# Weight chunks and cross-attention operands as high and low fp16 parts, with the probabilities normalised on GpSimd

### What is the reference?

```python
def L0_ffn(x):                         # W_base 1024x1024
    base = x @ W_base.T + b_base
    return base + gated_low_rank(x)    # 8 experts of rank 16

def L1_xattn(latents, context):        # 32 heads of 128, 4 kv heads
    hidden = concatenate([context, latents], axis=1)    # 1024 + 64 rows per batch
    q = latents @ Wq                   # 1024 x 4096
    k, v = hidden @ Wk, hidden @ Wv    # 1024 x 512 each
    attn = softmax(q @ k.T / sqrt(128))
    return (attn @ v) @ Wo             # 4096 x 1024

def L1_attn(x):                        # 32 heads of 128, 8 kv heads
    q, k, v = x @ wq.T, x @ wk.T, x @ wv.T   # widths 4096, 1024, 1024
    return (softmax(q @ k.T / sqrt(128)) @ v) @ wo.T

x = x + L0_xattn(ctx, norm(x))         # windowed attention, the first 55% of the time
x = x + L0_attn(norm(x))
x = x + L0_ffn(norm(x))
x = x + L1_xattn(norm(x), ctx)
x = x + L1_attn(norm(x))
x = x + L1_ffn(norm(x))                # a router and a bias, no large weights
```

### What was edited?

All chunks from `base0` on (`SPLIT`) are no longer multiplied in fp32. ScalarE writes 256 times the chunk, rounded to fp16, as its high part, in four parts of 1024 columns; VectorE writes the remainder as the low part over the chunk in its slot. The tokens get high and low parts as well, and TensorE adds three fp16 products (high high, high low, low high) where it had one fp32 product. The results are divided by 256 when they leave PSUM. Queries, keys, values, probabilities and the outputs of both later attentions are split in the same way: ScalarE's copy out of PSUM writes the high part, a new VectorE subtraction the low part. GpSimd splits the context's 32 tiles of keys and values between its other work (three instructions each), and it takes over the normalisation of the cross attention's probabilities from VectorE. `xv`'s two half products (64 rows each) become one of 128 rows.

The core of the diff:

```diff
+SPLIT_FROM = WEIGHTS.index("base0")
+SPLIT = WEIGHTS[SPLIT_FROM:]
+PARTS = 4
+PART = CHUNK // PARTS
+WSCALE = 256.0
...
 # ScalarE
+            def split_high(nm, lo=0, hi=PARTS):
+                s, v = loads[nm]
+                high, _, raw = split_parts(nm)
+                if lo == 0:
+                    act.wait_ge(slot_in[s], v)
+                    if high_free(nm):
+                        act.wait_ge(*high_free(nm))
+                for q in range(lo, hi):
+                    nc.scalar.activation(high[:, q], raw[:, q], ACT.Copy, scale=WSCALE).then_inc(S["wide_hi"], 1)
...
             for i in range(8):
                 proj_out(f"xq{i}", sq[:, 512 * i:512 * i + 512])
                 if i:
-                    turn_out(f"xq{i - 1}", xqT[:, :, 4 * (i - 1):4 * i, :].rearrange("p b h n -> p h b n"))
+                    turn_out(f"xq{i - 1}", xqTs[:, 0, :, 4 * (i - 1):4 * i, :].rearrange("p b h n -> p h b n"))
+                split_high(SPLIT[SPLIT.index("xq0") + i + 2])
...
 # VectorE
+            def split_low(nm, lo=0, hi=PARTS):
+                c = SPLIT.index(nm)
+                high, low, raw = split_parts(nm)
+                for q in range(lo, hi):
+                    dve.wait_ge(S["wide_hi"], PARTS * c + q + 1)
+                    V.scalar_tensor_tensor(low[:, q], raw[:, q], WSCALE, high[:, q], ALU.mult, ALU.subtract)\
+                        .then_inc(S["wide_lo"], 1)
...
             def x_norm(n):
                 k = n % 2
                 dve.wait_ge(S["t_exp"], n + 1)
                 link(V.tensor_tensor(xsum[:, k, 6:7], xsum[:, k, 4:5], xsum[:, k, 5:6], ALU.add))
-                link(V.reciprocal(xsum[:, k, 7:8], xsum[:, k, 6:7]))
-                V.tensor_scalar(xp[:, k, :], xp[:, k, :], xsum[:, k, 7:8], None, ALU.mult).then_inc(S["t_norm"], 1)
+                if n >= 2:
+                    dve.wait_ge(S["t_norm"], n - 1)
+                V.reciprocal(xsum[:, k, 7:8], xsum[:, k, 6:7]).then_inc(S["t_recip"], 1)
...
             for n in range(1, XTILES):
                 x_norm(n)
                 if n + 1 < XTILES:
                     x_max(n + 1)
+                x_probs_low(n)
+                x_low(n - 1)
+                if 8 <= n < 8 + PARTS:
+                    split_low("xo0", n - 8, n - 7)
...
             def groups(lo, hi, mask, scale, outputs=()):
                 group_max(lo, mask, scale)
                 group_max(lo + 1, mask, scale)
                 group_recip(lo)
                 for n in range(lo + 1, hi):
                     group_recip(n)
                     if n + 1 < hi:
                         group_max(n + 1, mask, scale)
+                    if outputs:
+                        if n - 2 >= lo:
+                            group_low(n - 2)
+                        split_low(outputs[n - lo - 1])
...
 # GpSimd
+            def split_kv(lo, hi):
+                for i in range(lo, hi):
+                    raw, low, high = kv_tile(i)
+                    if i:
+                        pool.wait_ge(S["kv_split"], i)
+                    nc.gpsimd.tensor_copy(kv_tmp, raw).then_inc(S["kv_hi"], 1)
+                    pool.wait_ge(S["kv_hi"], i + 1)
+                    nc.gpsimd.tensor_tensor(low, raw, kv_tmp, ALU.subtract).then_inc(S["kv_lo"], 1)
+                    pool.wait_ge(S["kv_lo"], i + 1)
+                    nc.gpsimd.tensor_copy(high, kv_tmp).then_inc(S["kv_split"], 1)
...
+            def x_normalise(n):
+                k = n % 2
+                pool.wait_ge(S["t_recip"], n + 1)
+                nc.gpsimd.tensor_scalar(xp[:, k, :], xp[:, k, :], xsum[:, k, 7:8], None, ALU.mult).then_inc(S["t_norm"], 1)
...
 # TensorE
+            def project_split(nm):
+                bank = bank_for(nm)
+                pe.wait_ge(S["hT_hi"], 2 * norms[0])
+                count = [0]
+                def emit(part, l, w, first):
+                    for k in range(2 * part, 2 * part + 2):
+                        count[0] += 1
+                        mm = nc.tensor.matmul(bank, l[:, k, :], w[:, 512 * (k % 2):512 * (k % 2) + 512],
+                                              start=count[0] == 1, stop=count[0] == 3 * KT)
+                        if count[0] == 3 * KT:
+                            mm.then_inc(S["proj_ps"], 1)
+                split_terms(nm, (hTs[:, 0], hTs[:, 1]), emit)
...
             def x_outputs(n):
...
+                    for i, (l, r) in enumerate(((vh, ph), (vh, pl), (vl, ph))):
+                        mm = nc.tensor.matmul(x_bank[n % 2][:, 0:P], l[:, hb], r, start=(k, i) == (0, 0), stop=(k, i) == (KVT - 1, 2))
```

More of the change, by code:

```diff
@@ L167, in build @@
         shared = spot[0]
-        vlat = place(2 * 512).rearrange("p (b n) -> p b n", b=B)
+        vlat = place(512)
         xp = place(2 * KV).rearrange("p (k n) -> p k n", k=2)
@@ L841, in project_tokens, with split_terms @@
                 mm.then_inc(S["proj_ps"], 1)
+            def split_terms(nm, stationary, emit):
+                c = SPLIT.index(nm)
+                high, low, _ = split_parts(nm)
+                for part in range(PARTS):
+                    pe.wait_ge(S["wide_lo"], PARTS * c + part + 1)
+                    emit(part, stationary[0], high[:, part], True)
+                    emit(part, stationary[0], low[:, part], True)
+                pe.wait_ge(S["hT_lo"], 2 * norms[0])
+                for part in range(PARTS):
+                    emit(part, stationary[1], high[:, part], False)
+            def project_split(nm):
[10 more added lines that the diff above has]
+                split_terms(nm, (hTs[:, 0], hTs[:, 1]), emit)
             def small_product(nm, w, cols):
@@ L896, in group_outputs, with output_split @@
                 mm.then_inc(S["g_pv"], 1)
+            def output_split(names, j):
+                c = SPLIT.index(names[j])
+                high, low, _ = split_parts(names[j])
+                last = j == len(names) - 1
+                for h, k in [(h, k) for h in range(2) for k in range(4)] if last else [(h, k) for k in range(4) for h in range(2)]:
+                    pe.wait_ge(S["wide_lo"], PARTS * c + k + 1)
+                    cols = slice(512 * h, 512 * h + 512)
+                    oh, ol = soTs[:, 0, 4 * j + k, :], soTs[:, 1, 4 * j + k, :]
+                    for i, (l, r) in enumerate(((oh, high[:, k, cols]), (oh, low[:, k, cols]), (ol, high[:, k, cols]))):
+                        mm = nc.tensor.matmul(y_ps[h], l, r, start=(j, k, i) == (0, 0, 0),
+                                              stop=(j, k, i) == (len(names) - 1, 3, 2), skip_group_check=True)
+                    if last and (h, k) == (0, 3):
+                        mm.then_inc(S["y0_ps"], 1)
+                mm.then_inc(S["y_ps"] if last else S["w_used"], 1)
             def output_chunk(names, j, oT):
+                if names[j] in SPLIT:
+                    output_split(names, j)
+                    return
                 w = chunk(pe, names[j])
@@ L949, in _, with emit @@
             for h in range(2):
[L950 to L953, removed]
+                pe.wait_ge(S["hT_hi"], 2 * norms[0])
+                count = [0]
+                def emit(part, l, w, first):
+                    for k in range(2 * part, 2 * part + 2):
+                        count[0] += 1
+                        mm = nc.tensor.matmul(y_ps[h], l[:, k, :], w[:, 512 * (k % 2):512 * (k % 2) + 512],
+                                              start=count[0] == 1, stop=False, skip_group_check=True)
+                        if count[0] == 3 * KT:
+                            mm.then_inc(S["w_used"], 1)
+                split_terms(f"base{h}", (hTs[:, 0], hTs[:, 1]), emit)
             pe.wait_ge(S["gate_ready"], 1)
@@ L987, in x_scores @@
                     pe.wait_ge(S["x_ready"], 2)
[L988 to L991, removed]
+                qh, ql = (xqTs[:, z, b, 8 * h + 2 * g:8 * h + 2 * g + 2, :].rearrange("p h n -> p (h n)") for z in range(2))
+                for i, (l, part) in enumerate(((qh, 1), (qh, 0), (ql, 1))):
+                    for c in range(2):
+                        lo = 1024 * c + 512 * part
+                        mm = nc.tensor.matmul(ps_s[:, n % 2, c], l, keys16[:, h, b, lo:lo + 512], start=i == 0, stop=i == 2,
+                                              skip_group_check=True)
                 mm.then_inc(S["t_s"], 1)
@@ L1267, in groups @@
                     group_turn_out(n)
+                    if n > lo and outputs:
+                        split_high(outputs[n - lo - 1])
                 group_out(hi - 1)
+                if outputs:
+                    split_high(outputs[-1])
             tokens_out(0)
@@ L1287, in _ @@
             tokens_out(2)
+            split_high("xq1")
             for i in range(8):
@@ L1338, in _ @@
                 x_out(n)
+                if 4 <= n < 4 + PARTS:
+                    split_high("xo0", n - 4, n - 3)
+            for i in range(1, 8):
+                split_high(f"xo{i}")
+            split_high("sq0")
```

(1 more changed line is left out.)

244 lines of the change are left out of this document (191 added, 53 removed).

### What does the profiler show before the change?

The page is one execution under the profiler, slowest core; times in us unless marked ns, Lnnn a source line. Parts: engine busy times, 40 slices in busy tenths (PEclk is TensorE's granted clock), DMA queues, the critical chain, the costliest instruction groups (busy, mean ns, idle before and its releaser), DMA issues.

```text
span 1388.6 us, 53899 instructions
## 1 busy us (share of the span) xinstructions
PE 1199.1 (86%) x24161; PEld 774.2 (56%) x24161; DVE 701.3 (51%) x1751; ACT 519.4 (37%) x1110; POOL 382.2 (28%) x382
## 2 busy tenths in 40 slices
PE   3999968788677768888997788899899999899996
PEld 1444434666565557766885344345677774344543
DVE  4588872786777668877996322100444430100202
ACT  0352112455344546665774031011455540011420
POOL 0274722783388327833441000000000000000100
PEclk9999989898888899999999899999999999999997
DMA  9020211001000101020003663675000007777460
GB/s 360 27 97 24 77 52 34 15 14 34 21 34 16 32 20 37 16 63 1 0 0 123 231 243 121 221 280 226 1 1 1 1 1 257 269 288 292 182 242 15
DMA packets 22752, 137.83 MB, mean 99 GB/s; under 512 B 4784, under 2 KB 9776, under 8 KB 15488
## 3 DMA queue, kind: packets, MB, share of 16 engines
q1 hardware_dynamic: 17328, 127.58, 25.2%
q0 software_dynamic: 5328, 8.95, 1.9%
HBM read 130.72 MB, written 5.80 MB: 98 GB/s over the span
## 4 chain that ended last, share of the span: by engine, by line
PE 61%; DVE 14%; issue 11%; POOL 7%; ACT 5%; DMA 1%; DVEq 0%; POOLq 0%; ACTq 0%
PE ps_o L840 7%; PE ps_s L840 7%; PE ps_s L700 6%; PE ps_s L991 4%; PE ps_vh L904 3%; PE ps_s L904 3%; PE ps_pt L710 3%; PE ps_pt L722 3%; POOL sorted_d L429 3%; PE ps_vh L1027 3%; PE ps_o L1027 2%; PE ps_pt L1016 2%; POOL arena L464 2%; DVE arena L1492 2%; PE ps_s L680 2%
## 5 line engine op out<-in xcount | busy, mean ns | idle before, releaser
L700 PE MATMUL ps_s<-wph,arena 64*30 64x64 f16 (+1 forms) x11264 | 166.8, 212 | 11.5 <-issue 10.7
L1165 ACT ACTIVATE arena<-ps_s 128x512 f32<-128x512 f32 x264 | 153.0, 594 | 56.0 <-PE ps_s L700 54.6
L700 PEld LDWEIGHTS ps_s<-wph,arena 64*30 64x30 f16 x11264 | 140.7, 96 | 43.2 <-issue 40.3
L429 POOL DMA_INDIRECT sorted_d<-arena,rowidx x128 | 129.2, 1009 | 33.6 <-issue 32.1
L477 POOL TENSOR_TENSOR small<-small 128x1 f32<-128x1 f32 (+1 forms) x11 | 6.1, 557 | 453.9 <-DVE small L1380 435.8
L464 POOL TENSOR_TENSOR arena<-ring 128x480 f16<-128x480 f32 (+1 forms) x88 | 91.2, 1058 | 99.3 <-DVE arena L1605 90.1
L464 POOL TENSOR_TENSOR arena<-arena 128x480 f16<-128x480 f32 (+1 forms) x88 | 91.7, 1062 | 88.1 <-DVE arena L1605 82.1
L680 PE MATMUL ps_s<-arena 64*30 64x30 f16 x5632 | 68.0, 179 | 35.0 <-issue 25.9
L840 PE MATMUL ps_o<-ring,arena 128*128 128x512 f32 x208 | 94.7, 609 | 0.3 <-ACT arena L1216 0.3
L840 PE MATMUL ps_s<-ring,arena 128*128 128x512 f32 x208 | 92.8, 600 | 0.0
L722 PE MATMUL ps_pt<-arena 128*30 128x64 f32 (+1 forms) x2816 | 84.9, 261 | 6.9 <-issue 5.8
(11 more groups left out here) (339 smaller groups left out, 2057.4 us busy)
## 6 DMA issues: line engine op xcount, KB each, us to landing
ring<-in_wstream SPq DMA_DIRECT2D x50, 2048.0 KB, 7.8
ring<-in_wstream SPq DMA_DIRECT2D x4, 1024.0 KB, 8.0
arena<-keys_d POOLq DMA_DIRECT2D x2, 2048.0 KB, 9.4
arena<-feat_d SPq DMA_DIRECT2D x10, 256.0 KB, 3.7
ring<-feat_d SPq DMA_DIRECT2D x10, 256.0 KB, 5.2
vals<-in_wstream SPq DMA_DIRECT2D x1, 2048.0 KB, 19.3
arena<-in_wstream SPq DMA_DIRECT2D x1, 2048.0 KB, 24.7
sorted_d<-arena,rowidx POOLq DMA_INDIRECT x128, 2.2
```

Source lines behind the costliest of these rows:

```text
L429: pool.indirect_dma_start(out=sorted_d[r], out_offset=bass.IndirectOffsetOnAxis(ap=rowidx[:, col:col + 1], axis=0), in_=fn[:, k, 64 * b:64 ...
L700: mm = nc.tensor.matmul(bank[32 * qd:32 * qd + TROWS, jj * O:(jj + 1) * O], xt[q, par, k, TROWS * a:TROWS * (a + 1)], wph[layer][q, k, hl, :],
L1165: nc.scalar.activation(y_sb[:, u % 2, 512 * i:512 * i + 512], y_bank[i % 2], ACT.Copy, scale=1.0 / WSCALE)\
```

### What were the times without the change?

| what | value |
|---|---|
| median of 3 runs | 1394.39 us (1387.81 to 1394.96) |
| the profiled execution: its time, its span | 1390.45 us, 1388.6 us |
| busy share PE, DVE, ACT, POOL | 86%, 51%, 37%, 28% |
| mean granted TensorE clock | 0.95 of full speed |
| share of PE in the chain that ended last | 61% |
| weight chunk of 2048 KB: issue to landing | 7.8 us, 50 chunks |
| HBM traffic in the first of 40 slices | 360 GB/s at a DMA share of 90% or more |
| stage from 890 to 960 us (query projections): PE busy, traffic | 69.76 of 70 us, 270 GB/s |
| stage from 1020 to 1080 us (cross attention): PE, DVE, ACT busy | 60.00, 29.48, 34.37 of 60 us |

### What did the forecast say?

The prediction took TensorE, busy nearly throughout on fp32 products, to bound the kernel from the FFN on. 1394 us less 41 us on chunks plus 1 us in the tiles gave about 1353 us, between 1326 and 1386.

### Faster or slower?

The edit cost 3.9% of the run time.

| | before | after |
|---|---|---|
| median | 1393.64 us (1387.81 to 1394.96, 4 runs) | 1448.31 us (1440.26 to 1450.93, 4 runs) |
| profiled execution: time, span | 1390.45 us, 1388.6 us | 1450.93 us, 1449.1 us |
| busy share PE, DVE, ACT, POOL | 86%, 51%, 37%, 28% | 78%, 66%, 47%, 41% |
| mean granted TensorE clock | 0.95 | 0.92 |

The ratio is 1.0391, with a 95% interval of 1.0340 to 1.0442: the change makes the kernel slower by about 55 us.

The account below looks back on a forecast made before the run.

Parts of the forecast that it names:

- The ring: Cross-attention tiles: transposes to reciprocal take 3.8 us of a 5.05 us period; normalisation and two handovers must fit 1.3 us.
- its new member: GpSimd's normalisation in the cross-attention tiles: estimated at 1.1 us, so 5.1 us a tile, +1 us in all.
- The forecast's strongest case for a slower kernel: Tiles: normalisation 2.2 us, 6.2 us a tile (+37 us), splits slow last attention a few us: 1397 us; slower, chance 0.10.
- The gain on chunks: Weight chunks from the FFN on, in three fp16 products: 41 us saved over projection, xo and base chunks and xv.
- The two base chunks: FFN stage: claimed to save 3 us.
- both projection stages with `xv`: Projections of cross and last attention: 1.1 us for each of some 20 chunks (22 us), and 8 us for xv, read once.
- the xo chunks: Cross attention's eight output chunks: claimed to save 8 us.
- The step from fp32 to three fp16 products: TensorE's weight chunks: eight fp32 products of about 7.3 us become 24 fp16 products, 5.2 us.
- The forecast's 7.3 us a chunk: TensorE's time before the change for a weight chunk's eight fp32 products, from 13 chunks in 94.7 us.
- the 6.2 us forecast: Time per split chunk, taken because four engines are close: TensorE 5.2 us, VectorE 4.9 plus 0.7 us, ScalarE about as much.
- the transfer rate: Loading a weight chunk: 2.1 MB at 360 GB/s takes 5.8 us.
- In the last attention: Last attention: splits stand in line between the softmax steps on VectorE and ScalarE, so no gain was given.

### Why was the prediction wrong?

The forecast was 1353 us, within 1326 to 1386 us; measured were 1448 us. The main cause is one instruction: GpSimd's normalisation of the cross attention's probabilities takes 3.04 us, and it stands in a ring of steps that each of the 32 tiles must go round; the tiles went from 177.5 to 246.2 us. With this one step put back on VectorE, where it takes 0.79 us, the tiles took 170.7 us and the kernel 1370.2 us, 78 us less, at a ratio of 0.9835 to the kernel before.

**The ring was seen, its new member mis-sized.** The forecast set out that a tile's transposes, copies, exponential and reciprocal take 3.8 us one after the other, that a normalisation with its handovers is added to that, and that 1.3 us would break even. The traces bear this out: with normalisations of 0.79 us (on VectorE), 2.00 us (on GpSimd, as a product of two operands) and 3.04 us (as in the change) the tiles took 4.98, 6.17 and 7.31 us on average, so the rest of the ring is 4.2 to 4.3 us in all three. What failed is the term put into it: "with one streamed operand of 1088 columns I estimate half that rate, 1.1 us". GpSimd's two-operand product was measured at 2.0 ns a column, and I halved it because one operand streams instead of two. The row gave no ground for that: in that product, the normalisation of the last attention, the second operand is itself four values per partition, broadcast along the columns, so it already was the case that I meant to price. And the change does not use that form. The form with a scalar takes 2.8 ns a column, more, not less: 3.04 us in every tile, and 2.97 us with a constant for the scalar, in a kernel that leaves the normalisation out. Against 1.1 us this is 1.9 us too little in each of 32 tiles, about 62 of the 69 us that the stage lost.

**The forecast's strongest case for a slower kernel had the right mechanism and too small a bound.** It named this instruction, at the two-operand rate of 2.2 us, and gave 1397 us. I took that rate for the upper end; it was not one. With the multiplication written as a product of two operands the instruction took 2.00 us and the kernel 1414.8 us, between that kernel and the one with VectorE.

**The gain on chunks, forecast at 41 us, came to 24 us in the stages that it was forecast for, less 8 us lost in the last attention.** The two base chunks were to give 3 us and their stage lost 1.2 us; both projection stages with `xv` were to give 30 us and gave 21 us, of which `xv` alone, whose products took 13.9 us before and 5.2 us after, is 8.7 us; the xo chunks were to give 8 us and their stage gave 4 us. The step from fp32 to three fp16 products is as forecast: 24 products take 5.19 us where a chunk took 6.87 us. (The forecast's 7.3 us a chunk averages in a few chunks at a lower granted clock, such as the first query chunk, 8.26 us at a clock of 0.91 from 881 to 900 us.) The larger shortfalls have three reasons.

- In the FFN and the first projection stage VectorE was the limit: its low part of a quarter chunk took 1.60 us on average instead of 1.22 us, so a projection chunk took 6.93 us instead of the 6.2 us forecast. GpSimd was splitting the context's keys and values beside it. When GpSimd did not, the same instruction took 1.22 us, and the two stages fell by 4.5 and 6.5 us. The layer norm's VectorE passes show the same: 0.54 us alone, 1.06 us beside GpSimd (two of them in 2.12 us). The forecast added up each engine's time as if it ran alone. The Trainium skill, page "SBUF — State Buffer", section "Who interferes with whom", states that a VectorE instruction with two SBUF inputs contends with a GpSimd instruction that reads SBUF, and one with at most one SBUF input outside the two-port modes does not. The traces agree: VectorE's pass over the queries, with one input in PSUM, kept its 0.68 us beside GpSimd's copies, and the low parts, with both in SBUF, did not. Whether the layer norm's passes, with one tensor input in SBUF, ran in such a mode no run here shows.
- From the xo chunks on the ring of three slots that the chunks are loaded into was the limit. A load took 8 to 11 us, and in the round read from the trace a slot was free for its next load only 18.9 us after the last one had begun (load, split, products), which for three slots is a chunk every 6.3 us; the DMA engines were busy for 0.81 of the time. With the normalisation on VectorE and two more slots the kernel took 1356.1 us, 14 us less than with three. The forecast weighed the transfer rate and the engines' times and left out how long a slot is held.
- In the last attention the forecast gave nothing, and it lost 7.7 us: the chunk's split stands between one group's softmax and the next on both ScalarE and VectorE, 9.84 us a group against 9.06 us. With these chunks in fp32 the stage was back at 85.1 us (93.0 us with the split, 85.3 us before).

**Splitting the cross attention's operands, which the forecast did not price by itself,** does not pay: with the normalisation on VectorE the tiles go from 178.8 us in fp32 to 170.7 us, 8 us, and the FFN and the projections ahead of them are 15 us longer, so the kernel with fp32 operands, at 1361.6 us, was 8.6 us faster.

What the change has to give is there once these costs are taken out: with the normalisation on VectorE, the cross attention and the last output chunks in fp32 and five slots the kernel took 1336.2 us, 3.9% less than before. What remains open are some 7 us of the profiled executions in the first 780 us, where nothing was changed and GpSimd's split had not begun: the kernels whose GpSimd splits keys and values later reached the FFN at 854.2 to 862.6 us, the others at 852.4 to 855.1 us. Executions of one kernel differ by as much (1440.3 to 1450.9 us), and each of these figures is from a single one.

### What carries over to other kernels?

Before work moves to an engine off the critical path, write down the ring of dependences that it joins, and price the new member by a measured instruction of the same engine, form and width; a rate of another form is no bound, and before a measured rate is halved, look at which operands the measured instruction read. When a change gives a streamed buffer more steps, count how long a slot is now held against load time and slot count, and not only each engine's busy time. And work that is moved to GpSimd should be priced for what it does to VectorE's instructions beside it as well.

### What did the runs show of the hardware that was not expected?

- On GpSimd a multiplication of 128 x 1088 fp32 in SBUF took 3.04 us with a scalar per partition, 2.97 us with a constant and 2.00 us with a second tensor operand broadcast along the columns. Over 32 instructions the first two spread by no more than 0.06 us and the last by 3 ns, so this is not the work of other engines beside them. VectorE did the first in 0.79 us.
- A VectorE pass over 128 x 1024 fp32 with two operands in SBUF took 1.22 us without GpSimd's copies and subtractions and 1.60 us on average beside them. These slowed down too: a subtraction of 512 columns from 1.16 to 2.01 us, a copy to fp16 from 0.62 to 1.49 us.
